# A two-layer graph kernel: row pitch of the gather buffers 260 instead of 256 elements, and other orders at the first and the last microseconds

## The chip, the cores and the metric

One core of a Trainium2 chip runs the kernel. The time is device microseconds of one launch. The kernel before took 4416.74 us (median of three runs, 4406.73 to 4417.03).

## What is computed

For each of 8 graphs with 2048 nodes and 256 features, two layers:

```
x: (8, 2048, 256) f32; adj: (8, 2048, 2048) int32, about 3 % ones
# layer 0
h   = relu(layernorm(x))
idx = the first 25 neighbours of every node (lowest index first), the row N where there are fewer
agg = max over k of h[idx[k]]            # a table row of zeros stands at index N
x   = x + relu(concat(h, agg) @ W0 + b0)
# layer 1
h   = relu(layernorm(x)) @ W1
e   = leaky_relu(h @ a1 [i] + h @ a2 [j], 0.4), where adj > 0, else -1e20
att = softmax(e, over i)
x   = x + gelu(att @ h)
```

## The kernel before

A graph is 16 tiles of 128 nodes. There is a round for each graph, with 16 steps `t`, and one more round (`drain`) at the end, since the second layer of a graph runs one round behind its first layer. Each engine has its own program, and semaphores order them.

- **Gather (GpSimd, L348 to L364).** The rows of `h` lie in a DRAM table. For each tile, GpSimd issues 25 indirect DMAs (L360), each fetching one neighbour's row of 1024 bytes for each of the 128 nodes of the tile. The first 13 go to the buffer `gb[0]`, the other 12 to `gb[1]`, whose slot 0 takes the maximum of the first chunk. Before a chunk it waits for `maxed[c]`, that is, until VectorE has reduced that buffer for the tile before; before a tile it waits for `idx_ready`.
- **Maximum (VectorE, `chunk_max`, L641).** It reads 13 rows of 256 through the view `p k c -> p c k`: for each of the 256 features, 13 elements one pitch apart. The result of chunk 0 goes to slot 0 of `gb[1]`, that of chunk 1 to `hl`, from which TensorE makes the first layer (L911 to L917), then ScalarE and VectorE the norm, and TensorE `h` and the scores of layer 1 (L927 to L936).
- **Neighbour search (VectorE, `search`).** It works on words of a tile three tiles ahead, from transposed signs of the adjacency matrix (TensorE, ScalarE).
- **Layer 1 ("items").** The rows of the softmax are tiles of the transposed matrix, 16 for a graph. An item is `blocked` (L425, ScalarE), `item_value` (L705 or L698, VectorE), the scaled relu (L432, ScalarE), `item_leaky` (L728, VectorE), exp (L439 or L442, ScalarE), `hz` (L739, VectorE), and `av` (L888, TensorE), which adds to an accumulator. The accumulator of all 16 output tiles would need 8 of PSUM's banks, and 4 are taken by other work (`ps_c`, `ps_t`, `ps_l`), so there are two sweeps of 8 steps: the first over all 2048 columns, which also gives the sum of the softmax, with `av` for output tiles 0 to 7 (8 matmuls), the second over columns 1024 to 2047 again for the output tiles 8 to 15. Each sweep ends with `flush`: gelu (L448), the residual add (L747) and a store of 1 MB.
- **The start (L692 on VectorE, L412 on ScalarE).** The first graph's rows are normalised in 8 pairs of tiles. Each pair goes from VectorE (statistics) to ScalarE (`root`, L388 and L390) to VectorE (`normaliser`, five small operations) to ScalarE (`norm_pair`, L396), and then to the table; the first gather waits for the last pair's store.
- **The end.** The drain round holds two sweeps of layer 1 for the last graph, 8 steps each, with nothing else beside them. `lk_of` and `blocked_of` use the gather buffers, which are free then, as further buffers.

Of the kernel before, what the change touches and what calls it, by code (L numbers as in the profile page):

```python
# [24 lines left out]
fp32 = mybir.dt.float32  # L25
# [7 lines left out]
P = 128  # L33
# [6 lines left out]
WORDS = N // WORD  # L40
CHUNKS = (13, 12)
PAIRS = TILES // 2
N_FIRST = 6
# [26 lines left out]
def graph_layers(nc, x, adj, W0, b0, W1, a1, const_f, const_i, out):  # L70
    ctx = ExitStack()
    with ctx:
# [6 lines left out]
        def sem(name):  # L79
# [49 lines left out]

        gb = [sb(f"gb{c}", [P, n + (c > 0), C], fp32) for c, n in enumerate(CHUNKS)]  # L130

# [41 lines left out]
            "sweep_done", "gelu_done", "xo_in", "res_ready", "out_stored", "order")}  # L173
        adj_in = [sem(f"adj_in{u}") for u in range(2)]
        first_in = [sem(f"first_in{m}") for m in range(PAIRS)]
        xn_in = [sem(f"xn_in{u}") for u in range(2)]
# [25 lines left out]
        def _(sp):  # L202
# [116 lines left out]
            def round_(b, tb, first=False, last=False, drain=False):  # L319

                for t in range(TILES):
                    step(b, tb, t, n=0 <= t - N_FIRST < PAIRS and not last and not drain, a=not drain and not (last and t >= 10),
                         l=not drain, e=(not first or t == 15) and not (drain and t == 15),
                         w=not first and not (b == 1 and t == 0), last=last)
# [42 lines left out]
        def _(act):  # L367
# [24 lines left out]
            def norm_pair(q, u, rows):  # L392
# [124 lines left out]
            def round_(b, first=False, last=False, drain=False):  # L517
                def pair(i, t0):
                    for u in range(2):
# [13 lines left out]
            round_(NB, drain=True)  # L533
            step(NB + 1, 0, 0, 0, n=False, a=False, l=False, new=False, old=True, fl=None, drain=True)
            flush(2 * NB - 1)


        @block.vector
        def _(dve):
# [7 lines left out]

            def statistics(o, src, slot, u, ready=None):

                n = o.mark(V.bn_stats(bn6[:, slot, :], src))  # L550
                dve.wait_ge(order, n)
                ins = V.bn_aggr(mv[u][:, slot, :], bn6[:, slot, :])
                if ready is not None:
                    ins.then_inc(ready, 1)
                else:
                    o.mark(ins)

# [93 lines left out]

            for m in range(PAIRS):
                u = m % 2
                dve.wait_ge(first_in[m], 16)
                if m >= 2:
                    dve.wait_ge(S["hn_ready"], m - 1)
                dve.wait_ge(order, o.n)
                statistics(o, first_rows(m)[:, 0, :], 0, u)
                statistics(o, first_rows(m)[:, 1, :], 1, u, S["stats_ready"])
                if m >= 1:  # L660
                    normaliser(o, m - 1, 1 - u, slice(0, 2))
                if m == 2:

                    read_words(o, 0)
                    search(o, 0, 0, True, False)
                    search(o, 0, 0, False, True)
            normaliser(o, PAIRS - 1, 1, slice(0, 2))

# [73 lines left out]
            def flush(o, f):  # L742
# [6 lines left out]
                ins.then_inc(S["res_ready"], 1)  # L749

            def take_s1(o, b):
# [80 lines left out]
            def round_(b, first=False, last=False, drain=False):  # L832
                def pair(i, t0):
# [9 lines left out]
                    end_order(o)  # L843
                for i in range(PAIRS):
                    pair(i, 2 * i)
# [3 lines left out]
            for b in range(2, NB - 1):  # L849
# [3 lines left out]
            o = Order(order)  # L853
            step(o, NB + 1, 0, 0, 0, n=False, words=False, nodes=False, l=False, g=False, new=False, old=True,
                 fl=None, drain=True)
            flush(o, 2 * NB - 1)


        @block.tensor
        def _(pe):  # L860
# [21 lines left out]

            def av(i, jj, u, drain):

                pe.wait_ge(S["exp_ready"], i + 1)
                pe.wait_ge(S["hz_ready"], i + 1)
                for k in range(8):
                    ins = T.matmul(ps_av[:, k * C:(k + 1) * C], lk_of(jj, u, drain)[:, k * P:(k + 1) * P], hz[jj][:, :],  # L888
                                   start=False, stop=False)
                ins.then_inc(S["av_done"], 1)  # L890

            def open_sweep(f):
# [11 lines left out]
            def step(b, i, u, t, a, l, old, drain):  # L904
# [13 lines left out]
                if old and t % 8 == 1:  # L918
                    open_sweep(b * 2 - 2 + t // 8)
                if old:  # L920
                    av(it - 2, 0, 1 - u, drain)
                if a:
# [8 lines left out]
                if l:  # L931
# [5 lines left out]
                    ins.then_inc(S["h_done"], 1)  # L937
                if old:
                    av(it - 1, 1, 1 - u, drain)
# [14 lines left out]
            def round_(b, first=False, last=False, drain=False):  # L954
                def pair(i, t0):
                    for u in range(2):
                        t = t0 + u
                        step(b, i, u, t, a=not drain and not (last and t >= 12), l=not drain,
                             old=not first and not (b == 1 and t == 0), drain=drain)
                for i in range(PAIRS):  # L960
                    pair(i, 2 * i)
# [6 lines left out]
            round_(NB, drain=True)  # L968
            step(NB + 1, 0, 0, 0, a=False, l=False, old=True, drain=True)

# [29 lines left out]
```

## Time and profile before

| | |
|---|---|
| runs | 4417.03, 4406.73, 4416.74 us |
| the profiled execution | 4413.37 us, of which 4411.6 us are the span from the first to the last instruction |
| busy share of the span | TensorE 60%, VectorE 83%, ScalarE 53%, GpSimd 72% |
| granted TensorE clock | 0.72 of full speed on average |
| 16 DMA engines | 58% busy between the first and the last gather |
| first gather issued, last gather issued | 53.14 us, 4199.81 us |

A group of instructions is named by line, engine, operation and tiles (out<-in). "Idle before" is time in which that engine did nothing just before such an instruction, with the one that it waited for. GpSimd's gather instruction counts as busy while it makes the descriptors; the time between two of them is listed as "issue". In the records an f32 matmul of `av` counts as two.

### The profile page before, as it was taken

How to read it: one execution, taken by the hardware profiler on the slowest of the kernel's cores; microseconds unless marked ns; L12 is line 12 of the kernel's file. 1: busy time of each engine (PE TensorE's matmuls, PEld its weight loads, DVE VectorE, ACT ScalarE, POOL GpSimd, SP SyncE). 2: the span in 40 equal slices, each digit the busy share in tenths (PEclk: the TensorE clock that was granted, in tenths of full speed). 3: DMA queues.
4: the chain of work that ended last, by engine and by line, in shares of the span. 5: the costliest groups of instructions: out<-in, count | busy, mean ns of one | idle time of the engine just before them, and what ended most of it. 6: DMA issues, size and time to landing. Idle time of an engine off the chain costs nothing.

```text
span 4411.6 us, 44559 instructions
## 1 busy us (share of the span) xinstructions
PE 2662.0 (60%) x13568; PEld 2016.4 (46%) x13568; DVE 3669.9 (83%) x7819; ACT 2347.7 (53%) x2505; POOL 3166.6 (72%) x3205
## 2 busy tenths in 40 slices
PE   2343446656666566665666656665566666766668
PEld 1222335444444444444544545444445454544456
DVE  5566679978998789988899878997799888997786
ACT  3222346654665446654566545664466545664377
POOL 4777777777777777777777777777777777777700
PEclk9655557777776777777767777777776777677779
DMA  5555555566555655566565665556655665554522
GB/s 189 154 162 176 181 166 190 173 199 189 175 187 179 210 183 172 171 199 197 168 198 177 191 192 182 187 179 199 188 174 185 192 199 174 174 192 153 151 64 67
DMA packets 397909, 776.26 MB, mean 176 GB/s; under 512 B 64739, under 2 KB 245862, under 8 KB 381286
## 3 DMA queue, kind: packets, MB, share of 16 engines
q0 software_dynamic: 153600, 419.64, 31.3%
q1 hardware_dynamic: 244070, 353.77, 24.5%
q8 instruction: 109, 1.79, 0.2%
q14 instruction: 130, 1.06, 0.1%
HBM read 689.26 MB, written 83.89 MB: 175 GB/s over the span
## 4 chain that ended last, share of the span: by engine, by line
POOL 48%; issue 17%; DVE 14%; PE 5%; DMA 3%; ACT 1%; POOLq 0%; DVEq 0%; ACTq 0%
POOL gb L360 48%; DVE hl L641 4%; DMA gb<-h_table,idx 3%; DVE gb L641 3%; PE ps_l L916 2%; PE ps_av L888 2%; DVE val L705 1%; DVE lk L728 1%; DVE cand L613 1%; DVE top L610 1%; PE ps_t L911 1%; PE ps_l L917 1%; DVE top L622 1%; DVE wt L616 1%; ACT hcat L473 0%
## 5 line engine op out<-in xcount | busy, mean ns | idle before, releaser
L360 POOL DMA_INDIRECT gb<-h_table,idx x3200 | 3165.9, 989 | 1033.6 <-issue 963.7
L888 PE MATMUL ps_av<-hz,lk 128*128 128x256 f32 x3840 | 1183.2, 476 | 263.2 <-DVE hz L739 263.0
L888 PEld LDWEIGHTS ps_av<-hz,lk 128*128 128x128 f32 x3840 | 923.6, 247 | 516.5 <-issue 337.4
L641 DVE TENSOR_REDUCE hl<-gb 128x256 f32<-128x3328 f32 x128 | 742.1, 5798 | 343.3 <-DMA gb<-h_table,idx 343.3
L641 DVE TENSOR_REDUCE gb<-gb 128x256 f32<-128x3328 f32 x128 | 751.2, 5868 | 16.4 <-DMA gb<-h_table,idx 16.3
L911 PE MATMUL ps_t<-cf,hl 128*128 128x128 f32 x512 | 113.7, 363 | 693.5 <-DVE hl L641 693.5
L432 ACT ACTIVATE lk<-val,s2p 128x2048 f32<-128x2048 f32 (+1 forms) x240 | 379.4, 1581 | 237.2 <-PE ps_av L888 237.2
L916 PE MATMUL ps_l<-w,hcat 128*128 128x256 f32 x1024 | 442.6, 607 | 86.4 <-ACT hcat L473 86.4
L728 DVE SCALAR_TENSOR_TENSOR lk<-val,lk 128x512 f32<-128x512 f32 x720 | 455.1, 686 | 10.8 <-ACT lk L432 10.8
L376 ACT ACTIVATE sg<-ps_c 128x2048 bf16<-128x2048 bf16 x128 | 240.2, 1876 | 388.8 <-PE ps_c L868 349.9
L425 ACT ACTIVATE nbt<-edge 128x2048 bf16<-128x2048 uint8 (+1 forms) x240 | 356.3, 1485 | 134.0 <-DVE m_p L705 101.3
L927 PE MATMUL ps_t<-cf,y 128*128 128x128 f32 x256 | 71.4, 371 | 585.9 <-ACT y L486 585.9
L911 PEld LDWEIGHTS ps_t<-cf,hl 128*128 128x128 f32 x512 | 75.1, 183 | 740.2 <-issue 740.2
L473 ACT COPY hcat<-ps_t 128x512 f32<-128x512 f32 x128 | 75.0, 586 | 593.3 <-PE ps_t L911 593.1
L916 PEld LDWEIGHTS ps_l<-w,hcat 128*128 128x128 f32 x1024 | 301.3, 308 | 190.3 <-ACT hcat L473 128.8
L927 PEld LDWEIGHTS ps_t<-cf,y 128*128 128x128 f32 x256 | 31.1, 169 | 609.5 <-ACT y L486 609.3
L705 DVE CUSTOM_DVE_ANT_0 val<-nbt,s_all 128x512 f32<-128x512 bf16 x480 | 303.1, 683 | 4.4 <-issue 2.6
L439 ACT ACTIVATE lk<-lk,nb 128x2048 f32<-128x2048 f32 x120 | 240.0, 2000 | 74.3 <-DVE lk L728 74.3
L934 PE MATMUL ps_l<-w,h1t 128*128 128x257 f32 x512 | 261.2, 664 | 28.1 <-ACT h1t L492 28.1
L801 DVE SCALAR_TENSOR_TENSOR x<-ps_l,xl 128x256 f32<-128x256 f32 x128 | 54.0, 422 | 255.2 <-PE ps_l L917 254.6
L372 ACT ACTIVATE sg<-ad 128x2048 bf16<-128x2048 int32 x128 | 242.9, 1897 | 6.2 <-DMA ad<-in_adj 6.2
L378 ACT ACTIVATE stage<-ps_c 128x2048 uint8<-128x2048 bf16 x128 | 239.6, 1872 | 0.0
(96 smaller groups left out, 3865.7 us busy)
## 6 DMA issues: line engine op xcount, KB each, us to landing
ad<-in_adj SPq DMA_DIRECT2D x128, 1024.0 KB
edge<-edges_t SPq DMA_DIRECT2D x128, 512.0 KB
gb<-h_table,idx POOLq DMA_INDIRECT x3200
edges_t<-stage SPq DMA_DIRECT2D x32, 1024.0 KB, 6.3
xl<-in_x SPq DMA_DIRECT2D x128, 128.0 KB
hl<-h_table SPq DMA_DIRECT2D x128, 128.0 KB
x_rows<-x SPq DMA_DIRECT2D x128, 128.0 KB
xo<-x_rows SPq DMA_DIRECT2D x16, 1024.0 KB
```

The lines of the kernel that those rows point to most:

```text
L360: pool.indirect_dma_start(gb[c][:, s + (c > 0), :], None, table[tb], bass.IndirectOffsetOnAxis(idx[u][:, k:k + 1], 0)).then_inc(gathered[c ...
L372: nc.scalar.activation(sg[:, :], ad[u][:, :], ACT.Sign).then_inc(S["signed"], 1)
L376: nc.scalar.activation(bits, sgt.rearrange("p (m n) -> p m n", n=P), ACT.Square).then_inc(S["bits_ready"], 1)
L425: nc.scalar.activation(blocked_of(jj, drain)[:, cols], edge[u][:, jj, cols], ACT.Identity, scale=BLOCKED, bias=-BLOCKED).then_inc(S["block ...
L432: nc.scalar.activation(lk_of(jj, u, drain)[:, 0:w], val[jj][:, 0:w], ACT.Relu, scale=1 - SLOPE, bias=s2p[:, bass.ds(j, 1)]).then_inc(S["re ...
L439: nc.scalar.activation(q[:, :], q[:, :], ACT.Exp, bias=bias, accum_out=za[:, bass.ds(j, 1)]).then_inc(S["exp_ready"], 1)
L641: V.tensor_reduce(dst, gb[c][:, :, :].rearrange("p k c -> p c k"), AX.X, ALU.max).then_inc(maxed[c], 1)
L705: ins = V.tensor_tensor_reduce(out=val[jj][:, p:p + PIECE], in0=off[:, p:p + PIECE], in1=s1_all[:, p:p + PIECE], scale=1.0, scalar=-3e38, ...
L728: ins = V.scalar_tensor_tensor(out=q[:, p:p + PIECE], in0=val[jj][:, p:p + PIECE], scalar=SLOPE, in1=q[:, p:p + PIECE], op0=ALU.mult, op1= ...
L888: ins = T.matmul(ps_av[:, k * C:(k + 1) * C], lk_of(jj, u, drain)[:, k * P:(k + 1) * P], hz[jj][:, :], start=False, stop=False)
L916: T.matmul(ps_l[:, 0:C], hcat[:, k, :], w0[:, k, :], start=k == 0, stop=False)
L934: T.matmul(ps_l[:, 0:C + 1], h1t[:, k, :], w1[:, k, :], start=k == 0, stop=k == 1)
```

## The change

The gather buffers become flat tiles with `PITCH = C + 4` elements for each row, and `gb` is a view of the first 256 of each. At the start, all 16 tiles' statistics come first, then one Ln, one Exp and one chain of the five small operations for all of them, then 16 norms on ScalarE. The neighbour search of tile 0 follows on that chain. In the drain round there is one sweep of 8 steps instead of two: the accumulators of output tiles 8 to 15 lie in `ps_c`, `ps_t` and `ps_l`, which are free by then, and every item has 16 matmuls. The last two flushes use separate buffers (`go`, and `ad[0]` and `ad[1]` for the residual and the result).

```diff
+PITCH = C + 4
-        gb = [sb(f"gb{c}", [P, n + (c > 0), C], fp32) for c, n in enumerate(CHUNKS)]
+        gb_flat = [sb(f"gb{c}", [P, (n + (c > 0)) * PITCH], fp32) for c, n in enumerate(CHUNKS)]
+        gb = [g[:, :].rearrange("p (k c) -> p k c", c=PITCH)[:, :, 0:C] for g in gb_flat]
...
-            return gb[0][:, 8:12, :].rearrange("p k c -> p (k c)").bitcast(bf16) if drain and jj else nbt
+            return gb_flat[0][:, 8 * C:12 * C].bitcast(bf16) if drain and jj else nbt
...
-            return gb[jj][:, 0:8, :].rearrange("p k c -> p (k c)") if drain and u == 0 else lk[jj]
+            return gb_flat[jj][:, 0:8 * C] if drain and u == 0 else lk[jj]
...
+        xo_last = ad[0][:, :].bitcast(fp32).rearrange("p (k c) -> p k c", c=C)
+        go_last = ad[1][:, :].bitcast(fp32).rearrange("p (k c) -> p k c", c=C)
```

The start, on ScalarE and VectorE:

```diff
+            def first_norms():
+                act.wait_ge(S["stats_ready"], PAIRS)
+                nc.scalar.activation(ln_first[:, :], mv_first[:, :, 1], ACT.Ln, bias=EPS).then_inc(S["ln_ready"], PAIRS)
+                act.wait_ge(S["ln_ready"], PAIRS)
+                nc.scalar.activation(rs0_first[:, :], ln_first[:, :], ACT.Exp, scale=-0.5).then_inc(S["rs0_ready"], PAIRS)
+                act.wait_ge(S["norm_ready"], PAIRS)
+                for m in range(PAIRS):
+                    for k in range(2):
+                        row = first_rows(m)[:, k, :]
+                        ins = nc.scalar.activation(row, row, ACT.Relu, bias=nmr_first[:, 2 * m + k:2 * m + k + 1],
+                                                   scale=rs_first[:, 2 * m + k:2 * m + k + 1])
+                    ins.then_inc(S["hn_ready"], 1)
...
-            for m in range(PAIRS):
-                u = m % 2
-                act.wait_ge(first_in[m], 16)
-                root(m, u, slice(0, 2))
-                norm_pair(m, u, first_rows(m))
+            first_norms()
...
+            def first_statistics(o):
+                for m in range(PAIRS):
+                    dve.wait_ge(first_in[m], 16)
+                    for k in range(2):
+                        n = o.mark(V.bn_stats(bn6_first[:, 2 * m + k, :], first_rows(m)[:, k, :]))
+                dve.wait_ge(order, n)
+                for m in range(TILES):
+                    ins = V.bn_aggr(mv_first[:, m, :], bn6_first[:, m, :])
+                ins.then_inc(S["stats_ready"], PAIRS)
...
+            first_statistics(o)
+            first_normaliser(o)
+            read_words(o, 0)
+            search(o, 0, 0, True, False)
+            search(o, 0, 0, False, True)
```

The end, on TensorE, ScalarE, VectorE and the queue of stores:

```diff
-            def av(i, jj, u, drain):
+            def av(i, jj, u, drain, whole=False, close=False):
...
-                for k in range(8):
-                    ins = T.matmul(ps_av[:, k * C:(k + 1) * C], lk_of(jj, u, drain)[:, k * P:(k + 1) * P], hz[jj][:, :],
+                for k in range(TILES if whole else PAIRS):
+                    ins = T.matmul(accumulator(k), lk_of(jj, u, drain)[:, k * P:(k + 1) * P], hz[jj][:, :],
                                    start=False, stop=False)
+                    if close and k == PAIRS - 1:
+                        close_sweep()
...
+            def flush_last():
+                act.wait_ge(S["sweep_done"], 2 * NB)
+                for k0, k1, accumulators in ((0, 4, ps_c), (4, 6, ps_t), (6, 8, ps_l)):
+                    ins = nc.scalar.activation(go_last[:, k0:k1, :], accumulators[:, :].rearrange("p (k c) -> p k c", c=C),
+                                               ACT.Gelu)
+                ins.then_inc(S["gelu_done"], 1)
...
-                for i in range(PAIRS):
+                for i in range(PAIRS // 2 if drain else PAIRS):
                     pair(i, 2 * i)
...
-            step(NB + 1, 0, 0, 0, a=False, l=False, old=True, drain=True)
+            step(NB, PAIRS // 2, 0, PAIRS, a=False, l=False, old=True, drain=True)
...
+                            if drain:
+                                sp.wait_ge(S["signed"], NB * TILES)
+                                sp.dma_start(xo_last, x1_dram[(b - 1) * N + HALF:b * N, :]
+                                             .rearrange("(k p) c -> p k c", p=P)).then_inc(xo_last_in, 16)
...
-            store_out(NB - 1, 1, 2 * NB - 1)
+            store_out(NB - 1, 0, 2 * NB - 2)
+            sp.wait_ge(S["res_ready"], 2 * NB)
+            sp.dma_start(out_rows[(NB - 1) * N + HALF:NB * N, :].rearrange("(k p) c -> p k c", p=P), go_last
+                         ).then_inc(S["out_stored"], 16)
```

## Rows read from the trace of the kernel before

**Rows 1.** The page: span, busy time by engine, and the chain's shares

```profile
span 4411.6 us, 44559 instructions
PE 2662.0 (60%) x13568; PEld 2016.4 (46%) x13568; DVE 3669.9 (83%) x7819; ACT 2347.7 (53%) x2505; POOL 3166.6 (72%) x3205
POOL 48%; issue 17%; DVE 14%; PE 5%; DMA 3%; ACT 1%; POOLq 0%; DVEq 0%; ACTq 0%
```

**Rows 2.** The waits: who waited for whom, us in total, times, longest us

```profile
POOL gb L360 <- issue: 963.7, 3161, 0.7
POOL gb L360 <- DVE gb L641: 16.2, 32, 1.6
DVE hl L641 <- DMA gb<-h_table,idx: 343.3, 80, 10.3
```

**Rows 3.** The timeline of GpSimd: first gathers of rounds 0 and 1, last gather

```profile
53.14 1.09 POOL L360 DMA_INDIRECT gb<-h_table,idx  x1 [51.88 <-DMA h_table<-h_all]
...
554.73 0.95 POOL L360 DMA_INDIRECT gb<-h_table,idx  x1 [0.30 <-issue]
...
4199.81 0.94 POOL L360 DMA_INDIRECT gb<-h_table,idx  x1 [0.30 <-issue]
```

**Rows 4.** The line of the gathers: duration ns, min/median/max

```profile
L360 POOL DMA_INDIRECT gb<-h_table,idx x3200: 942/946/3823, 53.1 to 4199.8; - x189
```

**Rows 5.** Lines of VectorE, the same columns: maximum, a contiguous reduce, two others

```profile
L641 DVE TENSOR_REDUCE gb<-gb x128: 5728/5866/5937, 74.9 to 4188.3; 128x256 f32<-128x3328 f32 x128
...
L676 DVE TENSOR_REDUCE m_t<-lk x2: 686/686/687, 49.4 to 51.2; 128x2 f32<-128x512 f32 x2
...
L760 DVE TENSOR_SCALAR s2p<-h_acc x8: 166/168/206, 596.9 to 4229.5; 128x16 f32<-128x16 f32 x8
...
L568 DVE TENSOR_SCALAR lt<-lt x136: 153/155/314, 18.7 to 4217.2; 128x1 f32<-128x1 f32 x72, 128x3 f32<-128x3 f32 x56, 128x2 f32<-128x2 f32 x8
```

**Rows 6.** The page: loads of the first rows, KB each, median us to landing

```profile
h_all<-in_x SPq DMA_DIRECT2D x8, 256.0 KB, 6.8
```

**Rows 7.** The timeline of the start: start us, us, what

```profile
4.55 3.09 SPq L207 DMA_DIRECT2D h_all<-in_x  x5
...
17.60 0.38 ACT L383 ACTIVATE wb<-ps_c 128x256 f32<-128x256 f32 x1 [1.60 <-PE ps_c L880]
...
19.13 0.16 DVE L572 SCALAR_TENSOR_TENSOR nmr<-mv,rs 128x2 f32<-128x2 f32 x1
...
22.45 0.42 DVE L578 TENSOR_TENSOR wv<-ps_c,wb 128x256 f32<-128x256 f32 x1
...
30.82 0.18 DVE L630 TENSOR_SCALAR idx<-top 128x25 int32<-128x25 f32 x1
...
48.80 1.09 ACT L396 ACTIVATE h_all<-h_all,nmr,rs 128x256 f32<-128x256 f32 x2 [1.02 <-DVE nmr L572]
```

**Rows 8.** The timeline of the end: start us, us, what

```profile
4247.51 6.25 PE L888 MATMUL ps_av<-hz,gb 128*128 128x256 f32 x16
...
4300.13 0.35 DVE L739 TENSOR_SCALAR hz<-h_all,rz 128x256 f32<-128x256 f32 x1
...
4311.49 0.35 DVE L739 TENSOR_SCALAR hz<-h_all,rz 128x256 f32<-128x256 f32 x1
...
4340.38 9.35 PE L888 MATMUL ps_av<-hz,gb 128*128 128x256 f32 x32
...
4377.20 7.07 PE L888 MATMUL ps_av<-hz,lk 128*128 128x256 f32 x32
...
4384.10 7.07 PE L888 MATMUL ps_av<-hz,gb 128*128 128x256 f32 x32
...
4402.30 1.88 ACT L448 ACTIVATE go<-ps_av 128x2048 f32<-128x2048 f32 x1 [6.07 <-PE ps_av L901]
...
4406.74 0.38 SPq L316 DMA_DIRECT2D out<-go  x1
```

**Rows 9.** The page: the DMA queue of the gathers, packets, MB, share of engines

```profile
q0 software_dynamic: 153600, 419.64, 31.3%
```

More of the change, by code:

```diff
@@ L174, in graph_layers @@
         adj_in = [sem(f"adj_in{u}") for u in range(2)]
+        xo_last_in = sem("xo_last_in")
         first_in = [sem(f"first_in{m}") for m in range(PAIRS)]
@@ L319, in round_ @@
             def round_(b, tb, first=False, last=False, drain=False):
-                for t in range(TILES):
+                for t in range(TILES // 2 if drain else TILES):
                     step(b, tb, t, n=0 <= t - N_FIRST < PAIRS and not last and not drain, a=not drain and not (last and t >= 10),
-                         l=not drain, e=(not first or t == 15) and not (drain and t == 15),
+                         l=not drain, e=(not first or t == 15) and not (drain and t == 7),
                          w=not first and not (b == 1 and t == 0), last=last)
@@ L533, in _ @@
             round_(NB, drain=True)
-            step(NB + 1, 0, 0, 0, n=False, a=False, l=False, new=False, old=True, fl=None, drain=True)
-            flush(2 * NB - 1)
+            step(NB, PAIRS // 2, 0, PAIRS, n=False, a=False, l=False, new=False, old=True, fl=None, drain=True)
+            flush(2 * NB - 2)
+            flush_last()
         @block.vector
@@ L546, in end_order, with first_normaliser @@
                 dve.sem_clear(order)
-            def statistics(o, src, slot, u, ready=None):
-                n = o.mark(V.bn_stats(bn6[:, slot, :], src))
-                dve.wait_ge(order, n)
[L552 to L556, printed above, removed]
+            def first_statistics(o):
[3 more added lines that the diff above has]
+                        n = o.mark(V.bn_stats(bn6_first[:, 2 * m + k, :], first_rows(m)[:, k, :]))
+                dve.wait_ge(order, n)
+                for m in range(TILES):
+                    ins = V.bn_aggr(mv_first[:, m, :], bn6_first[:, m, :])
+                ins.then_inc(S["stats_ready"], PAIRS)
+            def first_normaliser(o):
+                mean, var = mv_first[:, :, 0], mv_first[:, :, 1]
+                dve.wait_ge(S["rs0_ready"], PAIRS)
+                n = o.mark(V.tensor_tensor(lt_first[:, 0, :], rs0_first[:, :], rs0_first[:, :], ALU.mult))
+                dve.wait_ge(order, n)
+                n = o.mark(V.scalar_tensor_tensor(out=lt_first[:, 1, :], in0=var, scalar=EPS, in1=lt_first[:, 0, :],
+                                                  op0=ALU.add, op1=ALU.mult))
+                dve.wait_ge(order, n)
+                n = o.mark(V.tensor_scalar(lt_first[:, 0, :], lt_first[:, 1, :], -0.5, 1.5, ALU.mult, ALU.add))
+                dve.wait_ge(order, n)
+                n = o.mark(V.tensor_tensor(rs_first[:, :], rs0_first[:, :], lt_first[:, 0, :], ALU.mult))
+                dve.wait_ge(order, n)
+                V.scalar_tensor_tensor(out=nmr_first[:, :], in0=mean, scalar=-1.0, in1=rs_first[:, :],
+                                       op0=ALU.mult, op1=ALU.mult).then_inc(S["norm_ready"], PAIRS)
             def normaliser(o, q, u, cols):
@@ L650, in _ @@
             V.tensor_copy(cb[:, :], val[1][:, 0:C_COLS]).then_inc(S["bf16_ready"], 1)
[L652 to L667, printed above, removed]
+            first_statistics(o)
[3 more added lines that the diff above has]
+            search(o, 0, 0, False, True)
             dve.wait_ge(S["weights_in"], 16 * 4)
@@ L749, in flush, with flush_last @@
                 ins.then_inc(S["res_ready"], 1)
+            def flush_last(o):
+                dve.wait_ge(S["gelu_done"], 2 * NB)
+                dve.wait_ge(xo_last_in, 16)
+                dve.wait_ge(order, o.n)
+                V.tensor_tensor(go_last, go_last, xo_last, ALU.add).then_inc(S["res_ready"], 1)
             def take_s1(o, b):
@@ L843, in pair @@
                     end_order(o)
-                for i in range(PAIRS):
+                for i in range(PAIRS // 2 if drain else PAIRS):
                     pair(i, 2 * i)
@@ L853, in _ @@
             o = Order(order)
-            step(o, NB + 1, 0, 0, 0, n=False, words=False, nodes=False, l=False, g=False, new=False, old=True,
+            step(o, NB, PAIRS // 2, 0, PAIRS, n=False, words=False, nodes=False, l=False, g=False, new=False, old=True,
                  fl=None, drain=True)
-            flush(o, 2 * NB - 1)
+            flush(o, 2 * NB - 2)
+            flush_last(o)
         @block.tensor
@@ L919, in step @@
                     open_sweep(b * 2 - 2 + t // 8)
+                    if drain:
+                        open_last()
                 if old:
-                    av(it - 2, 0, 1 - u, drain)
+                    av(it - 2, 0, 1 - u, drain, whole=drain and t > 0)
                 if a:
@@ L937, in step @@
                     ins.then_inc(S["h_done"], 1)
-                if old:
+                if old and drain and t:
+                    av(it - 1, 1, 1 - u, drain, whole=True, close=t == 8)
+                    if t == 8:
+                        close_last()
+                elif old:
                     av(it - 1, 1, 1 - u, drain)
@@ L959, in pair @@
                              old=not first and not (b == 1 and t == 0), drain=drain)
-                for i in range(PAIRS):
+                for i in range(PAIRS // 2 if drain else PAIRS):
                     pair(i, 2 * i)
```

24 lines of the change are left out of this document (added).

## The prediction, made before the changed kernel was run

> **What bounds the kernel now.** I first read the busy shares. VectorE looks like the bound, 83% against GpSimd's 72%, but GpSimd's busy time is only the making of descriptors, and the chain that ended last is 48% GpSimd and 17% "issue", with VectorE at 14% [rows 1]. So I looked at what GpSimd waits for. Its idle time before gathers is 963.7 us in 3161 gaps of some 0.30 us each, the step from one gather to the next; for VectorE's maximum it waits 16.2 us in 32 places, none over 1.6 us [rows 2]. A gather takes 0.946 us [rows 4], with the gap 1.25 us, and 3200 of them 3998 us. From the first to the end of the last gather there are 4200.8 - 53.1 = 4147.6 us [rows 3], so 149 us are something else: 16 are the waits for the maximum, and the rest, some 133, gathers that took longer than 0.95 us. In round 0, which has both maxima in every tile but no layer 1, a tile takes (554.73 - 53.14) / 16 = 31.35 us [rows 3], which is 25 x 1.25 again; the long gathers come only with layer 1. So the run has three pieces: 53.1 us before the first gather, 4147.6 us at the pace of GpSimd's issue, and 210.8 us after it. VectorE has slack in the middle: it waits 343 us for gathered rows before the second maximum alone [rows 2].
>
> **The pitch.** A maximum reads 3328 elements in 5.87 us [rows 5]. A reduce that reads contiguous elements takes 0.686 us for 512; an operation on one element takes 0.155 us, so the contiguous pace is (0.686 - 0.155) / 512 = 1.04 ns an element, and the strided one (5.87 - 0.155) / 3328 = 1.72 ns. At the contiguous pace a maximum would be 3.6 us, some 2.2 less, about 570 us of VectorE's time over 256. What a pitch of 1040 bytes does is not in the trace; it lies between nothing gained (5.9 us) and the contiguous pace (3.6 us), and I see no reason for less than that or for more than 5.9. The nearest row is L760, 16 elements 257 apart (1028 bytes): 0.168 us, (168 - 155) / 15 = 0.9 ns an element [rows 5], on the side of the contiguous pace. It is weak, because small operations of one kind differ by as much from each other: those of L568 go from 153 to 314 ns. I take 3.6 us for the likelier, since 1024 bytes is the one step in these rows known to be slow.
>
> The Trainium skill (Advanced Engine Details and Errata, SBUF Cachelines) speaks against this: SBUF has lines of 16 bytes, and every access that goes to another line pays. At 1024 and at 1040 bytes every element is in another line, so by that rule the maximum stays at 5.9 us; L760, also in another line each time, doesn't clearly show the penalty. This is the first rival below.
>
> What 2.2 us are worth hangs on who waits. In the middle it is GpSimd, at 1.25 us a gather, that sets the pace, and it waits for the maximum only 16.2 us. Those waits are all shorter than the 2.2 us that even one faster maximum gives, so all 16 go. The 570 us otherwise become idle time of VectorE, waiting for gathered rows. At the end of the gathers one maximum stands on the path: 2.2 us. The long gathers stay, since round 0 shows that maxima don't cause them; the operations of layer 1 keep their number. Sum: 18.4 us with the fast maximum, 0 without.
>
> **The start.** The words of tile 0 are scaled by 17.98 us [rows 7], later than all rows of x can have their statistics (by my estimate: the loads are issued by 7.6 us [rows 7], with a median of 6.8 us to landing [rows 6], so 14.4 us, and then some 2.5 us for the last statistics and 16 aggregates). The Ln, the Exp and the chain of five then cost what they cost for the first pair, whose chain ended at 19.29 [rows 7]. The 16 norms take 8 x 1.09 = 8.7 us, to 28.0. The last norm ended at 49.89 before and the first gather came at 53.14, 3.25 us later [rows 3, 7]: now 31.3. The search took 22.45 to 31.00, 8.55 us [rows 7], and now starts at 19.3: ready at 27.9, hidden by 3.4 us. Stores of 256 KB every 1.09 us may land a little later, so the first gather comes between 31 and 35. The masks of tiles 1 to 3 follow the norms as before, so they move with them. Gain 21.8 us, at least 18, and it moves everything behind it, since GpSimd sets the pace.
>
> **The end.** Before, the first sweep goes at (4311.49 - 4300.13) / 2 = 5.68 us an item, ScalarE's and VectorE's pace, and the second at (4384.10 - 4377.20) / 2 = 3.45 us, TensorE's [rows 8]. The new single sweep has 16 items with twice the matmuls: 6.90 us each on TensorE, more than 5.68, so TensorE is the bound and the feeding is hidden by 1.2 us an item. The first `av` started at 4247.51; four more opening matmuls make that 4249.4 (I put 1.9 us on them, half of it would do). 16 x 6.90 = 110.4. TensorE ran slower after a pause: two items took 9.35 in place of 7.07 us at 4340, and 6.25 us for one at 4247 [rows 8]; I put 3 us on that once. 4362.8. The closing matmuls, 1.03 us twice: 4364.9. The gelu of the first half runs beside the last 8 matmuls, the second half's in three pieces takes 1.88 + 0.3; then the add and the store as before, from 4404.18 to 4411.6, 7.4 us [rows 8]: 4374.5. Gain 37.1 us. It could be 30, if the feeding leaves TensorE idle in the first items, or 40.
>
> **Sum.** Span 4411.6 - 21.8 - 37.1 - 18.4 = 4334.3 us. The profiled run was 1.8 us longer than its span, 4413.4, and the median of the runs lies 3.4 above that, at 4416.7. So 4336.1, and on the median 4339.5; I say 4340.
>
> **Rivals.**
> - *The pitch does nothing* (maximum at 5.9 us). Both ends give 58.9 us: 4416.7 - 58.9 = 4358 us. For it speaks that any step over a line could be what costs; against it, only L760. Chance 0.40.
> - *The feeding or the clock of TensorE bounds the last sweep.* At the pace of the slow row, 6.25 us for half an item, 16 items take 200 us and the end is 87 us later than summed, which takes all the gain and leaves 4427. Against it: the last 55 us of before ran at 3.45 us for half an item without a break, and the new sweep has as few pauses. A milder form, half of the items slow, gives 4383. Chance 0.04.
> - *Slower: the gathered rows land later at the new pitch.* The place is the last gather of a chunk. Half of the buffer's rows now start off a multiple of 32 bytes, and if a write there costs twice, the gathers' 31.3% of the DMA engines [rows 9] becomes 62.6%, beside 27% of others. VectorE then starts its maxima later, and GpSimd waits for them. It decides in favour of slower from 59 us / 128 = 0.46 us of new wait a tile; at 2 us a tile it is +256 us, 4416.7 - 59 + 256 = 4614 us. Against it: a chunk has 15 us between its last gather and the next use of its buffer, and the maximum takes at most 5.9 of them; transfers have much room. Chance 0.04.
>
> On that, the Trainium skill (DMA: Bandwidth & Descriptors, How a descriptor splits into AXI transactions) says that a descriptor starting off a 256-byte boundary has a first transaction of which part is unused; by its beats I estimate 40 in place of 32 for a row of 1024 bytes, a quarter more, so a share of 39%. That would stay hidden.
>
> **How the numbers follow.** The forecast has 0.48, the pitch without effect 0.40, the slow last sweep 0.04, the late rows 0.04, and 0.04 is left for mishaps at the start or the end that take half of their gain. A measurement of this kernel tells a change from none at about 0.3%, 13 us. Forecast and first rival are both beyond that: faster 0.91. The slow sweep is mostly within it or near: same 0.04. Slower 0.05. For the range, the forecast with the ends' best values (start 22, end 40) and 15 us fewer long gathers is 4320; the first rival with the ends' worst (18 and 30, 11 us less) is 4369, and 8 us more of long gathers, whose meeting with layer 1 shifts, 4377. I give 4318 to 4377.
>
> **What would show it.** The median duration of the maximum, 3.6 or 5.9 us, decides the pitch; then the wait of GpSimd for L641 near 0, VectorE's idle time before L641 up by some 500 us, VectorE's busy time down to 3100, and gathers still at 0.946 us with a round at 31.35 us a tile in round 0 and 32.4 later. The first gather should be at 31 to 35 us, the last gather's end to the span's end 171 us, with 32 records of `av` every 6.90 us. Wrong would be: gathers whose median isn't 0.946; a time between first and last gather that falls by more than 30 us, which would mean that maxima did cost GpSimd time in a way that round 0 hides; or growing waits for landed rows with waits of GpSimd behind them.

## The result and the profile after

The changed kernel took 4390.91 us (median of 17 runs, 4376.38 to 4400.72), the kernel before 4412.0 us beside it (17 runs, 4403.69 to 4419.14): a ratio of 0.9952, 95% interval 0.9941 to 0.9963. It is faster, by little more than a quarter of what was forecast. The profiled execution has a span of 4384.7 us against 4411.6.

The page of the changed kernel (the same three parts as in [rows 1], then VectorE's maxima):

```profile
span 4384.7 us, 44282 instructions
PE 2695.0 (61%) x13568; PEld 2036.0 (46%) x13568; DVE 3680.3 (84%) x7701; ACT 2292.8 (52%) x2444; POOL 3201.7 (73%) x3205
...
POOL 37%; DVE 20%; issue 16%; PE 8%; DMA 3%; ACT 2%; POOLq 0%; ACTq 0%; DVEq 0%
...
L695 DVE TENSOR_REDUCE hl<-gb 128x256 f32<-128x3328 f32 x128 | 775.1, 6056 | 307.2 <-DMA gb<-h_table,idx 306.9
L695 DVE TENSOR_REDUCE gb<-gb 128x256 f32<-128x3328 f32 x128 | 780.9, 6101 | 12.9 <-DMA gb<-h_table,idx 12.6
```

The maximum is slower, 6.10 us on average where the row of before has a median of 5.87 [rows 5]; it was forecast at 3.6. The line of the gathers on GpSimd (L378, which was L360) and what they waited for (us in total, times, longest us):

```profile
L378 POOL DMA_INDIRECT gb<-h_table,idx x3200: 942/946/3882, 32.3 to 4213.4; - x189
...
POOL gb L378 <- issue: 961.9, 3155, 0.6
POOL gb L378 <- DVE gb L695: 17.4, 38, 2.3
```

GpSimd's timeline, to be read against [rows 3]: the first gather, the first of round 1, and the last.

```profile
32.30 1.09 POOL L378 DMA_INDIRECT gb<-h_table,idx  x1 [31.05 <-DMA h_table<-h_all]
...
532.93 0.95 POOL L378 DMA_INDIRECT gb<-h_table,idx  x1 [0.30 <-issue]
...
4213.40 0.95 POOL L378 DMA_INDIRECT gb<-h_table,idx  x1 [0.30 <-issue]
```

These rows split the 26.9 us of the span into three. The start became 53.14 - 32.30 = 20.8 us shorter. The end, from the end of the last gather on, went from 210.8 to 4384.7 - 4214.35 = 170.4 us, 40.4 less. The middle, from the first gather to the end of the last, went from 4147.6 to 4182.0 us, 34.4 more. Round 0 has the pace it had, (532.93 - 32.30) / 16 = 31.29 us a tile; the loss is in the rounds with layer 1. GpSimd's waits for the maximum are the same to 1.2 us. The median gather is the same too, but GpSimd's busy time is 35 us more than before, 3201.7 against 3166.6 [rows 1]: more gathers are long. The sum of (duration - 0.949 us) over the gathers that took longer than that is 141 us before and 176 us after, worked out from all 3200 rows with their times in hundredths of a us; I call it the gathers' excess below.

The start and the end, for [rows 7] and [rows 8]:

```profile
19.12 0.38 ACT L401 ACTIVATE wb<-ps_c 128x256 f32<-128x256 f32 x1 [1.60 <-PE ps_c L930]
...
20.87 0.17 DVE L609 SCALAR_TENSOR_TENSOR go<-go 128x16 f32<-128x16 f32 x1
...
21.07 7.98 ACT L428 ACTIVATE h_all<-h_all,go 128x256 f32<-128x256 f32 x16 [1.16 <-DVE go L609]
...
29.32 0.18 DVE L684 TENSOR_SCALAR idx<-top 128x25 int32<-128x25 f32 x1
...
4260.72 5.60 PE L938 MATMUL ps_av<-hz,gb 128*128 128x256 f32 x16
...
4352.49 3.62 PE L938 MATMUL ps_av<-hz,gb 128*128 128x256 f32 x16
...
4359.40 3.62 PE L938 MATMUL ps_av<-hz,lk 128*128 128x256 f32 x16
...
4377.57 2.29 DVE L798 TENSOR_TENSOR ad<-ad 128x2048 f32<-128x2048 f32 x1 [2.24 <-ACT ad L484]
...
4379.89 0.38 SPq L359 DMA_DIRECT2D out<-ad  x1
```

One item of the last sweep takes 4359.40 - 4352.49 = 6.91 us, as it was summed, and TensorE has work all the time from the first item at 4260.72 on.

### The profile page after: what moved, and what is told of

Read it like the earlier page. It is cut to its first block, busy times and chain, and to the rows that moved or that the text cites. A ratio compares the mean times of both kernels' runs of the same rounds, so it can differ in the third digit from the quotient of the medians.

```text
span 4384.7 us, 44282 instructions
## 1 busy us (share of the span) xinstructions
PE 2695.0 (61%) x13568; PEld 2036.0 (46%) x13568; DVE 3680.3 (84%) x7701; ACT 2292.8 (52%) x2444; POOL 3201.7 (73%) x3205
## 3 DMA queue, kind: packets, MB, share of 16 engines
q0 software_dynamic: 153600, 419.64, 31.1%
q14 instruction: 128, 1.05, 0.1%
## 4 chain that ended last, share of the span: by engine, by line
POOL 37%; DVE 20%; issue 16%; PE 8%; DMA 3%; ACT 2%; POOLq 0%; ACTq 0%; DVEq 0%
POOL gb L378 37%; DVE hl L695 6%; DVE gb L695 4%; DMA gb<-h_table,idx 3%; PE ps_l L996 3%; PE ps_av L938 2%; DVE val L748 1%; DVE lk L771 1%; DVE cand L667 1%; DVE top L664 1%; PE ps_l L997 1%; PE ps_t L991 1%; DVE top L676 1%; DVE wt L670 1%; PE ps_c L938 1%
## 5 line engine op out<-in xcount | busy, mean ns | idle before, releaser
L378 POOL DMA_INDIRECT gb<-h_table,idx x3200 | 3200.9, 1000 | 1012.1 <-issue 961.9
L938 PEld LDWEIGHTS ps_av<-hz,lk 128*128 128x128 f32 x3712 | 913.0, 252 | 499.7 <-issue 321.3
L695 DVE TENSOR_REDUCE hl<-gb 128x256 f32<-128x3328 f32 x128 | 775.1, 6056 | 307.2 <-DMA gb<-h_table,idx 306.9
L695 DVE TENSOR_REDUCE gb<-gb 128x256 f32<-128x3328 f32 x128 | 780.9, 6101 | 12.9 <-DMA gb<-h_table,idx 12.6
L996 PE MATMUL ps_l<-w,hcat 128*128 128x256 f32 x1024 | 455.7, 621 | 86.4 <-ACT hcat L509 86.4
L460 ACT ACTIVATE lk<-val,s2p 128x2048 f32<-128x2048 f32 (+1 forms) x232 | 370.1, 1595 | 232.7 <-PE ps_av L938 224.8
L771 DVE SCALAR_TENSOR_TENSOR lk<-val,lk 128x512 f32<-128x512 f32 x704 | 444.6, 686 | 3.6 <-ACT lk L460 3.6
L748 DVE CUSTOM_DVE_ANT_0 val<-nbt,s_all 128x512 f32<-128x512 bf16 x480 | 303.3, 688 | 5.0 <-issue 2.6
```

The lines of the kernel that those rows point to most:

```text
L378: pool.indirect_dma_start(gb[c][:, s + (c > 0), :], None, table[tb], bass.IndirectOffsetOnAxis(idx[u][:, k:k + 1], 0)).then_inc(gathered[c ...
L460: nc.scalar.activation(lk_of(jj, u, drain)[:, 0:w], val[jj][:, 0:w], ACT.Relu, scale=1 - SLOPE, bias=s2p[:, bass.ds(j, 1)]).then_inc(S["re ...
L695: V.tensor_reduce(dst, gb[c][:, :, :].rearrange("p k c -> p c k"), AX.X, ALU.max).then_inc(maxed[c], 1)
L748: ins = V.tensor_tensor_reduce(out=val[jj][:, p:p + PIECE], in0=off[:, p:p + PIECE], in1=s1_all[:, p:p + PIECE], scale=1.0, scalar=-3e38, ...
L771: ins = V.scalar_tensor_tensor(out=q[:, p:p + PIECE], in0=val[jj][:, p:p + PIECE], scalar=SLOPE, in1=q[:, p:p + PIECE], op0=ALU.mult, op1= ...
L938: ins = T.matmul(accumulator(k), lk_of(jj, u, drain)[:, k * P:(k + 1) * P], hz[jj][:, :], start=False, stop=False)
```

## The experiments

Two theories stood at first. Theory A: the pitch costs the middle. Theory B: the new start shifts how the work of the engines meets, and that costs it. All kernels below are compared with the kernel before in runs beside them.

**One part alone.** The change without the pitch:

```diff
-PITCH = C + 4
+PITCH = C
```

> The changed kernel with a pitch of 256: only the start and the end are changed. In the changed kernel the maxima took 6.1 us against 5.87 before, and the middle (first gather to end of last gather) 4182 us against 4148, while both ends were 61 us shorter. Theory A (the pitch costs the middle): middle near 4148 us, maxima at 5.87, ratio to before 1 - 61/4412 = 0.986, some 4351 us. Theory B (the middle's growth came with the other order of the start, by how gathers and VectorE's work fall together): middle near 4182 us and ratio near 0.994 although the maxima are at 5.87 us.

Measured: 4354.1 us, ratio 0.9863 (0.9849 to 0.9878). The maxima took 5.87 and 5.80 us, the first gather was at 30.75 and the last ended at 4179.04, a middle of 4148.3 us.

The kernel before with the pitch of 260 (and the flat buffers) alone:

> The kernel before with the pitch of 260 alone. Theory A: maxima 6.1 us, middle near 4182, ratio 1 + 34/4412 = 1.008, some 4447 us. Theory B: ratio near 1.000, with the maxima at 6.1 us.

Measured: 4455.43 us, ratio 1.0096 (1.0081 to 1.0111), maxima of 6.10 and 6.06 us, a middle of 4182.5 us. Theory A holds and B falls: the pitch alone makes the middle longer, and the new start and end alone don't. The two ratios multiply to 0.9958, near the whole change's 0.9952. The ends alone are the fastest form of this change, and the pitch takes back two thirds of their gain.

**Writing or reading.** The gathers write the buffers and the maxima read them. These two kernels give each side its own pitch:

```diff
+        gb_read = [g[:, 0:(n + (c > 0)) * C].rearrange("p (k c) -> p k c", c=C) for c, (n, g) in enumerate(zip(CHUNKS, gb_flat))]
...
-                V.tensor_reduce(dst, gb[c][:, :, :].rearrange("p k c -> p c k"), AX.X, ALU.max).then_inc(maxed[c], 1)
+                V.tensor_reduce(dst, gb_read[c][:, :, :].rearrange("p k c -> p c k"), AX.X, ALU.max).then_inc(maxed[c], 1)
```

> The changed kernel, where the gathers write rows with a pitch of 260 and the maxima read the same buffer with a pitch of 256 (so that the maxima are not those of the rows). The buffers are zeroed once at the start. If the slower maxima cost the middle (A1): middle near 4148, maxima 5.87 us, ratio 0.986. If the gathers' writes at the new pitch cost it (A2): middle near 4182, maxima 5.87 us or above, ratio 0.995.

Measured: 4355.45 us, ratio 0.987 (0.9855 to 0.9884), middle 4145.3 us, maxima 5.87 us.

> The opposite: gathers write with a pitch of 256, the maxima read with 260 (so that the maxima are not those of the rows). A1: maxima 6.1 us, middle near 4182, ratio 0.995. A2: middle near 4148, ratio 0.986 although the maxima take 6.1 us.

Measured: 4399.32 us, ratio 0.996 (0.9944 to 0.9976), middle 4196.3 us, maxima 6.10 us. So it is the reading. Rows written at a pitch of 1040 bytes cost nothing that shows.

**The disputed cost by itself.** More reduces behind the end of the program, each of 13 elements for up to 256 outputs, at steps of 1 to 316 elements:

```diff
+                for step in (1, 2, 4, 8, 16, 32, 64, 128, 256):
+                    n = o.mark(V.tensor_reduce(wt[:, 0:step], flat[:, 0:13 * step].rearrange("p (k c) -> p c k", c=step),
+                                               AX.X, ALU.max))
+                    dve.wait_ge(order, n)
+                for step in (256, 257, 258, 260, 264, 272, 280, 288, 300, 304, 316):
+                    n = o.mark(V.tensor_reduce(wt[:, :], flat[:, 0:13 * step].rearrange("p (k c) -> p k c", c=step)[:, :, 0:C]
+                                               .rearrange("p k c -> p c k"), AX.X, ALU.max))
+                    dve.wait_ge(order, n)
+                n = o.mark(V.tensor_reduce(wt[:, :], flat[:, 0:13 * C].rearrange("p (c k) -> p c k", k=13), AX.X, ALU.max))
...
```

> The changed kernel with 21 further reduces behind its last operation on VectorE, of 13 elements each for up to 256 outputs, from h_all with steps of 1 to 316 elements: the disputed cost by itself. If one step of 1024 bytes is slow and others aren't (the prediction's reason), steps 257 to 316 take 3.6 us and only 256 and 260 some 6. If every step beyond a line of 16 bytes pays alike, all steps from 4 or 8 elements on take 1.7 ns an element, 5.8 us for 3328. If the alignment of the step matters (260 is a multiple of 4 elements but not of 64 bytes), the times differ among 257 to 316 by some tenths of a us around 5.9. The reduce of 13 contiguous elements for each output takes 3.6 us.

The rows of the second loop in its order, steps of 256, 257, 258, 260, 264, 272 and 280 elements (start us, us), and behind the gap the reduce of 13 contiguous elements for each output:

```profile
4385.76 5.72 DVE L805 TENSOR_REDUCE wt<-h_all 128x256 f32<-128x3328 f32 x1
...
4391.52 6.15 DVE L805 TENSOR_REDUCE wt<-h_all 128x256 f32<-128x3328 f32 x1
...
4397.70 6.36 DVE L805 TENSOR_REDUCE wt<-h_all 128x256 f32<-128x3328 f32 x1
...
4404.10 5.98 DVE L805 TENSOR_REDUCE wt<-h_all 128x256 f32<-128x3328 f32 x1
...
4410.12 6.10 DVE L805 TENSOR_REDUCE wt<-h_all 128x256 f32<-128x3328 f32 x1
...
4416.25 5.72 DVE L805 TENSOR_REDUCE wt<-h_all 128x256 f32<-128x3328 f32 x1
...
4422.01 7.01 DVE L805 TENSOR_REDUCE wt<-h_all 128x256 f32<-128x3328 f32 x1
...
4452.84 3.62 DVE L808 TENSOR_REDUCE wt<-h_all 128x256 f32<-128x3328 f32 x1
```

The rest were 5.77 (288), 6.12 (300), 5.72 (304) and 6.05 us (316). No step is fast. Steps of a multiple of 16 elements, 64 bytes, take 5.72 to 5.77 us; all others take 5.98 or more, and 280 elements 7.01. 260 is one of the others. The small steps of the first loop, by line and form (the last number before the bar's end is the mean in ns), for 8, 4 and 2 elements:

```profile
L801 DVE TENSOR_REDUCE wt<-h_all 128x8 f32<-128x104 f32 x1 | 0.3, 339 | 0.0
L801 DVE TENSOR_REDUCE wt<-h_all 128x4 f32<-128x52 f32 x1 | 0.2, 242 | 0.0
L801 DVE TENSOR_REDUCE wt<-h_all 128x2 f32<-128x26 f32 x1 | 0.2, 179 | 0.0
```

The two contiguous reduces, 0.686 us for 512 elements [rows 5] and 3.62 us for 3328, lie on a line of 1.04 ns an element and 0.153 us besides. That line gives 180 ns for the step of 2 elements, which took 179, but 207 for the step of 4, which took 242. From 4 elements to 8, 52 more elements cost 97 ns, 1.87 ns each. So a step of 8 bytes has the contiguous pace, the slow pace is there at a step of 16 bytes, and the pitch could not end it.

**Why a quarter of a microsecond costs 34 us.** VectorE has slack and GpSimd doesn't wait more. Two theories: load (more time on VectorE costs in proportion) and phase (gathers come every 1.25 us, and what counts is which of VectorE's operations they meet). A second, useless reduce behind each maximum adds time there at pitch 256:

```diff
-                V.tensor_reduce(dst, gb[c][:, :, :].rearrange("p k c -> p c k"), AX.X, ALU.max).then_inc(maxed[c], 1)
+                V.tensor_reduce(dst, gb[c][:, :, :].rearrange("p k c -> p c k"), AX.X, ALU.max)
+                V.tensor_reduce(spare[:, 0:8], gb[c][:, :, 0:8].rearrange("p k c -> p c k"), AX.X, ALU.max
+                                ).then_inc(maxed[c], 1)
```

> Pitch 256, new start and end (ratio 0.986 alone, middle 4148 us), with a second small reduce of 8 columns behind each maximum: some 0.25 us more of VectorE's time in the same place as the slow maximum's. If time there is what costs the middle, however it arises: middle near 4182 us, ratio near 0.995. If it is something in how a pitch of 260 is read: middle stays at 4148, ratio 0.986.

Measured: 4386.73 us, ratio 0.9948 (0.993 to 0.9966), middle 4178.2 us. The time alone, without the pitch, costs what the pitch costs.

> The same with 24 columns, some 0.6 us more per maximum. If VectorE's load costs in proportion (theory: less slack): twice to three times as much, middle 4220 to 4240 us, ratio 1.003 to 1.007. If only the meeting of gathers (one each 1.25 us) and VectorE's operations counts (theory: phase): anything between 4140 and 4190, not in proportion.

Measured: 4390.69 us, ratio 0.9956 (0.9938 to 0.9973), middle 4176.2 us. More than double the time costs no more. The 4220 to 4240 us of the load theory weren't reached.

Fewer columns take time away:

```diff
+                V.tensor_reduce(dst[:, 0:236], gb[c][:, :, 0:236].rearrange("p k c -> p c k"), AX.X, ALU.max
+                                ).then_inc(maxed[c], 1)
```

> Pitch 256, new start and end, with maxima over 236 of the 256 columns, so that columns 236 to 255 of the maxima are not made; some 0.45 us less per maximum. Load theory: fewer long gathers and waits, middle 4148 - 15 (the waits) - up to 60, some 4080 to 4135 us, ratio 0.972 to 0.983. Phase theory: 4130 to 4170, ratio 0.982 to 0.991.

Measured: 4354.9 us, ratio 0.9871 (0.9853 to 0.9889), middle 4154.9 us. Less load on VectorE, and not faster than the ends alone, where the load theory had 4135 us at most.

One full step of the gathers less, and one more:

> Pitch 256, new start and end, maxima over 200 of the 256 columns (columns 200 to 255 of the maxima are not made): each maximum shorter by 1.25 us, just one step of the gathers. So far the time of the gathers over 0.949 us each was 143 us at pitch 256, 176 at 260, 167 with 0.25 us more, 138 with 0.6 more and 154 with 0.45 less. Phase theory (the cost repeats with the gathers' 1.25 us): 135 to 150 us again, and waits for the maximum below 14: middle 4130 to 4150, ratio 0.983 to 0.987. Load theory: 143 minus at least 30, middle below 4120.

Measured: 4346.85 us, ratio 0.9849 (0.9833 to 0.9866), middle 4143.5 us.

> The same with a second reduce of 52 columns behind each maximum, 1.2 us longer. Phase theory: gathers' time over 0.949 us near 143 us again, but more waits of GpSimd for VectorE (48 us at 0.6 more, so 80 to 150 here): middle 4210 to 4290. Load theory: more of both, the first over 180 us.

Measured: 4491.89 us, ratio 1.0174 (1.0146 to 1.0202), middle 4280.0 us. Here VectorE's slack no longer covers every tile: it waits 178 us for gathered rows before the second maximum, where it waited 336 with the ends alone, and GpSimd waits for it:

```profile
POOL gb L379 <- DVE spare L697: 154.3, 75, 5.2
```

The kernels that reduce with one `tensor_reduce` at pitch 256 or 260 in one table, in order of the maximum's time. All sums are worked out from all gathers of one profiled execution each (the excess as above; the gaps as the time between gathers beyond 0.301 us; the last column as that part of the excess which lies in gathers of 1.05 to 2.5 us beside the first step of an item, `item_value`, L741 and L748 of the changed kernel; beside means overlapping in time). The kernel of the measured steps is the changed kernel up to its end, so it shows how far two executions of one program differ.

| time of a maximum against 5.87 us | middle, us | gathers' excess, us | longer gaps, us | beside `item_value`, us |
|---|---|---|---|---|
| 1.25 less | 4143.5 | 144 | 8 | 54 |
| 0.45 less | 4154.9 | 154 | 10 | 62 |
| 0 (the kernel before) | 4147.6 | 141 | 16 | 48 |
| 0 (ends alone) | 4148.3 | 143 | 14 | 53 |
| 0 (written at 260, read at 256) | 4145.3 | 140 | 15 | 52 |
| 0.24 more (the change) | 4182.0 | 176 | 15 | 74 |
| 0.24 more (the measured steps) | 4174.2 | 166 | 17 | 74 |
| 0.24 more (pitch alone) | 4182.5 | 177 | 15 | 75 |
| 0.24 more (written at 256, read at 260) | 4196.3 | 182 | 22 | 82 |
| 0.25 more | 4178.2 | 167 | 20 | 78 |
| 0.6 more | 4176.2 | 138 | 48 | 40 |
| 1.2 more | 4280.0 | 148 | 142 | 50 |

The excess isn't in proportion to the load. It is 140 to 143 us in the three kernels at 0, 166 to 182 in the five at 0.24 and 0.25 more, and back at 138 with 0.6 more. It is alike at a step less, at 0 and at about a step more, 144, 140 to 143, and 148 us. That is what phase gives; lengths between these were hardly tried, so the curve over one step isn't known. The last column moves with it, roughly, while the part beside the leaky step stays at 69 to 73 us in all of these kernels. The gaps are the part that load gives, small up to 0.25 us more and steep from 0.6 on. So 0.6 us more costs about as much as the change for another reason: 34 us more of gaps and 5 us less of excess, where the change has 1 and 33.

The meeting itself can be seen in one place, tile 7 of round 4. First the ends alone, then the change (GpSimd and VectorE: start us, us):

```profile
2323.96 5.86 DVE L695 TENSOR_REDUCE hl<-gb 128x256 f32<-128x3328 f32 x1
...
2329.75 0.68 DVE L748 CUSTOM_DVE_ANT_0 val<-nbt,s_all 128x512 f32<-128x512 bf16 x1
...
2330.22 1.03 POOL L378 DMA_INDIRECT gb<-h_table,idx  x1 [0.30 <-issue]
```

```profile
2342.61 6.11 DVE L695 TENSOR_REDUCE hl<-gb 128x256 f32<-128x3328 f32 x1
...
2348.64 0.68 DVE L748 CUSTOM_DVE_ANT_0 val<-nbt,s_all 128x512 f32<-128x512 bf16 x1
...
2349.46 1.29 POOL L378 DMA_INDIRECT gb<-h_table,idx  x1 [0.30 <-issue]
```

The gather began 0.47 us after the first piece of L748 there and 0.82 here, and took 1.03 and 1.29 us. Of the gathers of 1.05 to 2.5 us, 71 lie beside pieces of L748 with the ends alone and hold 22 us of excess, and 99 with the change, with 34 us: 12 of the 33 us more. Beside L741, the other form of the same step, lie 85 in both, with 31 and 40 us: another 10. Gathers over 2.5 us are one with the ends alone (2.6 us of excess) and seven with the change (18.2 us): another 16, but this part is not firm, since the measured steps' execution of the same program has three of them (8.2 us), and "0.25 more" two. Each of the seven has the residual add L790 or a run of three and more of layer 1's operations beside it.

**What holds a gather.** Long gathers lie beside operations of VectorE with two inputs in SBUF. If these hold them, a faster maximum that is made of such operations must make the kernel slower:

```diff
-                V.tensor_reduce(dst, gb[c][:, :, :].rearrange("p k c -> p c k"), AX.X, ALU.max).then_inc(maxed[c], 1)
+                f = gb_flat[c]
+                n = o.mark(V.tensor_tensor(f[:, 0:6 * C], f[:, 0:6 * C], f[:, 6 * C:12 * C], ALU.max))
+                dve.wait_ge(order, n)
+                n = o.mark(V.tensor_tensor(f[:, 0:3 * C], f[:, 0:3 * C], f[:, 3 * C:6 * C], ALU.max))
...
```

> Pitch 256, new start and end; each maximum as five tensor_tensor maxima of contiguous pieces (3072 elements with two inputs in SBUF) in place of one strided reduce: by the contiguous pace 3.2 us and five overheads, some 4.0 us against 5.87. If VectorE's time is what matters, middle at or below 4148 us, ratio 0.982 to 0.986. If gathers are held up by VectorE's operations with two inputs in SBUF (theory from which operations lie beside long gathers), 8 us more of such work in each tile lengthen 4 to 6 more gathers by 0.3 to 0.4 us in each of 128 tiles, in round 0 too, where tiles take 31.25 us now: middle 4148 + 150 to 300, ratio 1.02 to 1.05.

Measured: 4593.09 us, ratio 1.0408 (1.039 to 1.0425), middle 4382.8 us, excess 381 us, although the operations of a maximum add up to 1.76 + 0.96 + 3 x 0.42 = 4.0 us. VectorE has more idle time than in any other kernel here (1022 us before the first of the five), and the kernel is the slowest of all. Round 0, without layer 1, slows too. VectorE's wait for gathered rows, then the first gather of tile 0, a gather and the two operations beside it, and the first gather of round 1:

```profile
DVE gb L696 <- DMA gb<-h_table,idx: 1022.4, 185, 14.2
...
31.97 1.09 POOL L378 DMA_INDIRECT gb<-h_table,idx  x1 [30.71 <-DMA h_table<-h_all]
...
83.75 1.75 DVE L696 TENSOR_TENSOR gb<-gb 128x1536 f32<-128x1536 f32 x1
83.92 2.40 POOL L378 DMA_INDIRECT gb<-h_table,idx  x1 [0.30 <-issue]
85.54 0.96 DVE L698 TENSOR_TENSOR gb<-gb 128x768 f32<-128x768 f32 x1
...
563.53 0.95 POOL L378 DMA_INDIRECT gb<-h_table,idx  x1 [0.30 <-issue]
```

A tile takes (563.53 - 31.97) / 16 = 33.22 us in place of 31.3, and the gather that met the operation of 1.75 us took 2.40.

The tree also writes more than the strided maximum does, which could be what holds a gather in place of the second input. The traces speak against that. With the ends alone, 1049 gathers have nothing but the strided maxima beside them: their mean is 0.946 us and the longest took 0.958. Beside MATCH_REPLACE8 of the search (one input, 200 or 256 outputs, 0.35 or 0.41 us), with no operation of two inputs near, there are 339, and the longest took 0.964 us. Beside pieces of the leaky step alone (two inputs, 512 outputs) there are 177, with a mean of 1.27 us. In the next run these pieces have 256 outputs and take 0.42 us, about as MATCH_REPLACE8, and the 245 gathers beside them alone still have a mean of 1.08 us, the longest 1.31.

**Shorter operations.** The ends alone, with the leaky step in pieces of 256:

```diff
-                for p in range(0, w, PIECE):
+                for p in range(0, w, PIECE // 2):
```

> Pitch 256, new start and end, with the leaky step's operations (two inputs in SBUF, 0.62 us for 512 elements) made of 256 elements, twice as many. If a gather that meets such an operation waits for its end, shorter operations shorten the wait: the gathers' time over 0.949 us beside these operations alone, 56 us in 148 places at 512, falls to 25 to 35 us, and the middle from 4148 to some 4120, ratio 0.980. Against it stand four more operations' overhead for each item (0.08 us each), 0.3 us more of VectorE's time, which cost up to 30 us when it was put behind the maximum. If it is the whole row of operations that holds the gather: no fall, ratio 0.987 to 0.995.

Measured: 4349.79 us, ratio 0.9847 (0.9831 to 0.9864), middle 4145.8 us. The excess beside this step alone fell from 56 to 31 us (25 us if only gathers over 1.05 us count, as in the expected 25 to 35), and in all from 143 to 125; but the gaps rose from 14 to 28 us. So the shorter operations do shorten the meetings, but the middle was expected at some 4120 us and hardly moved: against the ends alone (0.9849 to 0.9878) the difference isn't certain.

## Why the prediction was wrong

- *What bounds the kernel* was right: GpSimd's issue, in three pieces. Round 0 kept its pace, and the median gather its 0.946 us.
- *The start* was summed to a first gather at 31.3 us; it came at 32.3. The words were scaled 1.5 us later than before, at 19.50, and the 16 norms took 7.98 us and not 8.7. The search was hidden, with idx ready at 29.50. Why the words came later wasn't looked into.
- *The end* was summed to 171.5 us with a fast maximum; it took 170.4 with a slow one, 3.3 us less than the sum has without the 2.2 us of the pitch. Of these, 2.2 us lie ahead of the new sweep's first item: it began 4260.72 - 4214.35 = 46.4 us after the last gather, and 4249.4 - 4200.8 = 48.6 were summed. The two ends together gave 61.2 us for the 58.9 that were summed. TensorE was the bound at 6.91 us an item. The last store was issued 4.8 us before the end, where it was 4.9 before.
- *The pitch* was the first term that failed: 2.2 us less for a maximum, measured 0.24 more. I took the step of 1024 bytes for the slow one because it is the one in the rows known to be slow; but no row had another step of 16 bytes or more that was known to be fast. L760 [rows 5] couldn't carry it: 15 elements at the slow pace would be 26 ns where it showed 13, and the difference is less than that between small operations that I named myself. The Trainium skill's rule (Advanced Engine Details and Errata, SBUF Cachelines), that an access pays for going to another line of 16 bytes, was right: the steps measured agree, 242 ns at 16 bytes where the contiguous pace gives 207, and 179 at 8 bytes where it gives 180. I had also excluded that it could become slower. That it depends on multiples of 64 bytes was in neither.
- *The middle* was the second term that failed, and the larger: 16.2 us of waits were to go and the rest to stay; the waits stayed (17.4 us) and the middle grew by 34.4 us. The step was "The long gathers stay, since round 0 shows that maxima don't cause them". The premise held and the conclusion didn't: the maxima don't hold gathers, but their length sets where the operations that do hold them fall in a rhythm of 1.25 us. The sentence on the range had 8 us for that shift; the excess in the runs lies between 5 us less and 39 us more than with the ends alone, and 33 us more in the changed kernel.
- *The rivals.* The pitch without effect was nearest, with 4358 us; the ends alone, which is that case, took 4354.1. But the pitch had an effect, of a kind that no rival named. The rival that was to make it slower had the gathered rows land later; but writing at 260 cost nothing, and the gathers' queue has 31.1% of the DMA engines after the change against 31.3% [rows 9], neither 62.6% nor the 39% of the estimate, whose 40 beats a row are those of the worst offset alone. TensorE's clock didn't bound the last sweep: the granted clock was 0.94 of full speed from 4260 to 4300 us and 1.00 from there to 4366.

What stays open: each row of the table is one profiled execution, and two of one program differ by 10 us of excess; the two forms of `item_value` hold some 22 of the 33 us more, and the rest is not placed firmly; why a few gathers take over 2.5 us, and why they are seven in one execution and three in another of the same program, was not tried.

## What to carry to other kernels

An engine that never waits for another can still be slowed by it: look at the durations of its instructions, not only at its waits, and at what runs beside the long ones. If its rhythm is fixed, a change of 0.24 us elsewhere moves all meetings, and here that cost 0.8 to 1%. So where a small change has an effect that its size doesn't explain, make a run in which a useless operation of the same length stands in its place: it tells the effect of the time from that of what the operation does. And a suspected cost of an access pattern is cheaper to measure in one extra loop behind the end of the kernel than to argue from a row of 16 elements.

## What the runs showed of the hardware that I had not expected

- A VectorE reduce of 3328 f32, 13 for each output, takes 5.72 to 5.77 us at the four steps measured that are multiples of 64 bytes, 5.98 to 6.36 us at the others but one, 7.01 at 1120 bytes, and 3.62 us contiguous.
- A `tensor_tensor` with both inputs in SBUF can hold an indirect gather that GpSimd issues: 2.40 us in place of 0.95 beside one of 1.75 us. Not each time: with the maxima as trees, 437 gathers have nothing but tree operations beside them, and 272 of these took over 1.05 us. The Trainium skill (SBUF — State Buffer, Who interferes with whom) has such an operation contend with GpSimd's reads only, and tells of a probe in which it did not stall a DMA; here the trace shows it stalled. A gather reads its indices from SBUF (`idx`), which would fit the first half of that; no run here tells whether it is this read that is held.
- The strided `tensor_reduce` of 6 us doesn't: round 0 has 32 of them and 31.3 us a tile, 25 undisturbed gathers, and of the 1049 gathers beside nothing else the longest took 0.958 us.
